# Token periods of a linear-attention layer: the turned output's copy earlier on ScalarE, the rank comparison later on VectorE

### Which function is being tuned?

```python
# x: (16, 2048, 1024); two layers, each x + layernorm(layer(layernorm(x)))
def attn(x, w_qkv, w_out):                 # layer 1: causal linear attention, 16 heads of 64
    q, k, v = split_heads(x @ w_qkv.T)
    q, k = elu(q) + 1, elu(k) + 1          # "phi"
    # for each token: S += k v^T; z += k; out = (S q) / max(z . q, 1e-6)
    return out @ w_out.T

def ffn(x, w_router, ...):                 # layer 2
    scores = x @ w_router
    _, idx = top_k(scores, 512)            # done here by ranks: how many scores are larger
    x_sel = x[idx]                         # softmax attention and a gated MLP on these tokens
    x_sel = x_sel + softmax_attention(rmsnorm(x_sel))
    x_sel = x_sel + (silu(h2 @ W1.T) * (h2 @ W2.T)) @ W3.T     # h2 = rmsnorm(x_sel)
    return x.at[idx].set(x_sel)
```

### Which lines change?

On VectorE, `rank_tile(n - 2)` moves from behind `x_shift` to behind the residual and the first phi of the period. On ScalarE, `turned_o(n)` comes ahead of the last three evictions (fourth q/k group and both v groups) in periods with n of 4 and more; with n below 4 the order stays.

```diff
@@ vector_program, loop over the periods
                 if n + 8 < 36:
                     x_shift(n + 8)
-                if n >= 2:
-                    rank_tile(n - 2)
                 if n >= 1:
                     ao_stats(n - 1, 0)
                 mask_A(n, 1)
@@
                     residual(n - 1)
                 for key in groups[:1]:
                     phi(key)
+                if n >= 2:
+                    rank_tile(n - 2)
                 normalise(n)
                 last_pair_state(n)
@@ scalar_program, loop over the periods
                 state_copy(n)
                 rest = groups[3 if n >= 4 else 0:]
-                for key in rest[:-1]:
-                    evict(key)
+                if n < 4:
+                    evict(rest[0])
                 turned_o(n)
-                for key in rest[-1:]:
+                for key in rest[1 if n < 4 else 0:]:
                     evict(key)
```

### Where does the old version spend its time?

How to read it: one execution, slowest core, us unless ns; L and a number is a source line. 1 busy time by engine, 2 the same in 40 slices (tenths; PEclk the granted TensorE clock), 3 DMA queues, 4 the chain that set the end, 5 groups by cost and what they waited for, 6 DMA issues and landing times.

```text
span 1223.2 us, 22484 instructions; the slowest of 8 cores (1212.7 to 1223.2 us)
## 1 busy us (share of the span) xinstructions
PE 1005.0 (82%) x6724; PEld 493.1 (40%) x6724; DVE 722.3 (59%) x1688; ACT 572.4 (47%) x1199; POOL 200.7 (16%) x501
## 2 busy tenths in 40 slices
PE   2698689999998889888878786396748879999994
PEld 1244344444444444444434343242323334444441
DVE  3434677888888877777786655853545630243343
ACT  2464446656565564645545232464545643333121
POOL 2000012212212121113214112120100011023000
PEclk9899889999999998979999988598969989999997
DMA  8960455455454544322445935469632439564011
GB/s 228 175 131 12 119 124 128 106 122 119 96 119 112 117 113 96 96 57 83 138 96 102 125 94 119 97 135 167 108 81 42 76 53 145 91 103 141 35 52 51
DMA packets 135205, 128.60 MB, mean 105 GB/s; under 512 B 106118, under 2 KB 106630, under 8 KB 134320
## 3 DMA queue, kind: packets, MB, share of 16 engines
q1 hardware_dynamic: 116688, 76.60, 28.5%
q0 software_dynamic: 17824, 50.33, 22.3%
q10 hardware_dynamic: 576, 0.24, 0.1%
HBM read 114.56 MB, written 20.97 MB: 111 GB/s over the span
## 4 chain that ended last, share of the span: by engine, by line
PE 50%; DVE 24%; issue 11%; ACT 7%; DMA 6%; DVEq 1%; ACTq 0%; POOL 0%; POOLq 0%; SPq 0%
PE pj L1510 12%; PE pj L1452 11%; PE pOO L1541 7%; PE pj L1460 5%; DMA arena<-arena 4%; DVE arena L775 3%; PE pj L1762 2%; DVE arena L735 2%; DVE arena L810 2%; PE pj L1494 2%; DVE arena L762 2%; PE pOO L1762 2%; PE pXY L1762 2%; DVE arena L724 2%; DVE arena L837 2%
## 5 line engine op out<-in xcount | busy, mean ns | idle before, releaser
L1452 PE MATMUL pj<-arena 128*128 128x512 bf16 x1280 | 295.3, 386 | 2.3 <-DVE arena L902 1.3
L1452 PEld LDWEIGHTS pj<-arena 128*128 128x128 bf16 x1280 | 123.5, 99 | 151.4 <-issue 13.7
L1510 PE MATMUL pj<-arena 128*128 128x512 bf16 (+1 forms) x704 | 160.2, 386 | 4.9 <-ACT arena L1223 1.9
L1460 PE MATMUL pj<-arena 128*128 128x512 bf16 x640 | 157.0, 394 | 1.2 <-ACT arena L1204 1.2
L1541 PE MATMUL pOO<-arena 128*128 128x512 bf16 x512 | 136.7, 416 | 21.8 <-ACT arena L1253 12.1
L724 DVE SCALAR_TENSOR_TENSOR arena<-arena 128x512 bf16<-128x512 f32 x128 | 86.2, 689 | 59.4 <-ACT arena L1182 59.1
L1510 PEld LDWEIGHTS pj<-arena 128*128 128x128 bf16 (+1 forms) x704 | 67.9, 99 | 90.0 <-issue 14.4
L1181 ACT ACTIVATE arena<-pj 128x512 f32<-128x512 f32 x128 | 76.0, 594 | 56.5 <-DVE arena L724 31.8
L518 POOL TENSOR_TENSOR arena<-arena 128x1 f32<-128x1 f32 x32 | 6.0, 189 | 532.9 <-DVE arena L758 532.9
L735 DVE TENSOR_TENSOR arena<-pXY,arena 128x512 bf16<-128x512 f32 x128 | 81.8, 680 | 18.5 <-PE pXY L1526 18.2
L1460 PEld LDWEIGHTS pj<-arena 128*128 128x128 bf16 x640 | 62.2, 101 | 74.4 <-issue 12.6
(11 more groups left out here) (193 smaller groups left out, 1528.6 us busy)
## 6 DMA issues: line engine op xcount, KB each, us to landing
arena<-x_in SPq DMA_DIRECT2D x64, 512.0 KB, 4.7
out<-arena SPq DMA_DIRECT2D x32, 512.0 KB, 3.0
arena<-w POOLq DMA_DIRECT2D x23, 256.0 KB, 5.1
arena<-w POOLq DMA_DIRECT2D x10, 512.0 KB, 11.9
arena<-w POOLq DMA_DIRECT2D x5, 1024.0 KB, 22.0
arena<-aqk POOLq DMA_DIRECT2D x16, 256.0 KB, 12.7
arena<-fqk POOLq DMA_DIRECT2D x16, 256.0 KB, 8.4
arena<-av POOLq DMA_DIRECT2D x2, 1024.0 KB, 29.6
```

The source lines that it names most:

```text
L1452: r = e.matmul(dst[:, 0:512], wa.c(key[2] * 1024 + k * 128, 128), xlnT.c(base + k * 512, 512), start=(k == 0), stop=(k == 7))
L1460: r = e.matmul(dst[:, 0:512], xlnT.c(base + k * 512 + (key[1] % 4) * 128, 128), wa.c(16384 + key[2] * 4096 + k * 512, 512), start=(k == 0) ...
L1510: r = e.matmul(dst[0:m, 0:512], src.c(a + k * m, m), xlnT.c(b * 4096 + k * 512, 512), start=(k == 0), stop=(k == 7))
```

### What were the times without the change?

| | before |
|---|---|
| median of three runs | 1227.14 us (1221.15 to 1227.57) |
| profiled execution: slowest core's span | 1223.2 us (cores from 1212.7) |
| TensorE busy (PE) | 1005.0 us, 82% |
| VectorE busy (DVE) | 722.3 us, 59% |
| ScalarE busy (ACT) | 572.4 us, 47% |
| GpSimd busy (POOL) | 200.7 us, 16% |
| granted TensorE clock, mean of core 1 | 0.930 |
| chain that ended last | PE 50%, DVE 24%, issue 11%, ACT 7%, DMA 6% |

### What was predicted before the run?

It took middle periods with a long rank comparison as bound by VectorE. Gains of 5 us (last four periods) and 4 (twelve long), less 2 (eight short), made about 7 us net: 1220.5 us, range 1211 to 1229.

### Faster or slower?

Change in run time: +2.2%.

| | before | after |
|---|---|---|
| median | 1225.05 us (1221.15 to 1227.57) | 1253.09 us (1250.67 to 1254.20) |
| ratio, 95% interval | | 1.0218 (1.0184 to 1.0251) |
| profiled execution: slowest core's span | 1223.2 us (core 1) | 1249.1 us (core 7) |
| TensorE, VectorE, ScalarE busy | 1005.0, 722.3, 572.4 us | 1014.9, 738.5, 574.4 us |
| granted clock, mean of that core | 0.930 | 0.914 |

The kernel became 2.2% slower; the median of the kernel before is now that of four runs. The whole loss lies in the periods. From the first to the last kept scores of the loop they take 577 to 585 us on the eight cores before and 603 to 607 us after; what follows takes 494 to 501 us before and 491 to 499 us after.

A forecast was written before the change was run, and what follows sets the result against it.

The forecast's parts named there:

- Nothing is added or removed: Middle periods with a long rank comparison: the change only reorders work; the moved comparison and its gaps take 3.1 us.
- Lets the statistics, the second mask and the residual run that much earlier ... some 2 us: VectorE, middle periods: with the comparison behind the residual, these run some 2 us earlier, as far as TensorE's projection lets them.
- The attention sums then wait no more: TensorE, middle period with a long comparison: its 1.39 us stand before the attention sums ends.
- The comparison fills the 0.51 us ... in which VectorE waited for those sums: VectorE, middle periods: the moved comparison fills its wait for the attention sums, 22.1 us over 18 periods.
- The schedule's net at full clock: Token periods: 0.3 us gained in each of twelve with long comparisons, 0.2 us given back in each of eight short ones.
- the sum itself: Whole kernel: 5 us from the last four periods, plus 4 from twelve long, less 2 from eight short; net about 7.
- Mostly in the last, light periods (up to 4.5 us each): TensorE's 23.6 us of waits for the residual lie mostly there; 1.2 us gained in each of the last four periods.
- Ends the 12.1 us in which TensorE waited for the copy, but the next projection then waits for the kept scores: Earlier copy on ScalarE: ends TensorE's copy wait; the new wait costs about 0.2 us a period where the comparison is short.
- The way to the other side that I named: Copy waits for turned output; ScalarE's fourth eviction 0.6 us later in 24 periods, delaying the next projection: 1234 us; slower 0.12.

### Why was the prediction wrong?

The forecast was 1220.5 us with a range of 1211 to 1229; the kernel took 1253.09.

The main cause: the rank comparison, moved behind the residual, no longer runs while VectorE waits for the output projection but stands on the path from the attention sums to the next projection. TensorE waits no more ahead of the attention sums and waits longer ahead of that projection. In periods 8 to 18 its idle time there grew from about 0.9 to about 1.95 us, its granted clock fell to half (no such time before, 30.7 us after), and these periods became 16.4 us longer. With four unread matmuls put into the idle time of each period the half clock was gone and the same periods took 209.7 us in place of 224.0, against 207.6 before: 14.3 us, about half of the whole loss of 28.0 us, is the price of the half clock in these periods, and 2.1 us is left. The whole kernel fell from 1253.1 to 1240.8 us by it.

A second cause was seen and not tested: in its new place the comparison meets an operation of GpSimd, and one of its short instructions lasts until that one ends (up to 1.2 us in place of 0.35, or 1.0 in place of 0.22). This is 15 us more of work on VectorE over all periods, 4.2 us of it in periods 8 to 18 and 2.8 in periods 4 to 7, where the kernel lost 1.5 us at full clock. No run moved the GpSimd operation, so how much of the loss hangs on it stays open.

The steps, one by one:

- "Nothing is added or removed", with a comparison of 3.1 us in its new place as in the old: no instruction was added, but 25 of the comparisons on each core became up to 0.8 us longer. The forecast had no term for this.
- "Lets the statistics, the second mask and the residual run that much earlier ... some 2 us": right at full clock only. In periods 8 to 18 the residual starts 9.2 us behind the kept scores before, 7.3 us with the change and the filled idle time, and 8.9 us with the change alone, as the slow projection takes the gain back. Even with the filling the sums are normalised no earlier than before (13.1 us behind the kept scores against 13.0).

- "The attention sums then wait no more": right for the middle. The 10.0 us that TensorE waited there for the residual between 195 and 475 us are gone.
- "The comparison fills the 0.51 us ... in which VectorE waited for those sums": right, but only half of the account. That wait fell from 46.4 to 5.4 us over all periods, and the wait of the statistics for the projection, which the comparison had filled until then, rose from 14.8 to 64.9 us. The exchange brought no gain even at full clock, and the second wait also grows with every slow projection.
- The schedule's net at full clock: 0.3 us gained in a long period, 0.2 lost in a short one. For single periods the sizes were near. The two periods with long comparisons that mostly stayed at full clock took 19.42 and 19.24 us against 19.49 and 19.62 (comparisons of 12 and 15 tiles, lengthened by 0.2 us and not at all); the short ones 4 to 7, with no half clock before or after, lost 0.2 to 0.6 us, 0.4 on average, and their comparisons were 0.5 to 0.8 us longer. With the clock held up by the filling, the periods 8 to 18 lost 2.1 us where I had counted about 3 gained: the net was small, with the wrong sign. The comparisons were 4.2 us longer there, so at most some 2 us of gain would be left without that (an estimate from these two numbers, not tested).
- **The step that failed is the sum itself: it took every matmul at its length of before and had no term for the granted clock.** The forecast took the later projection as 0.2 us a period, and its wait was 1 us longer, after which the first half of the projection took 3.1 to 3.5 us in nine of the eleven periods (medians of the cores; 1.89 before). This term alone does not make up the miss: with the clock held up in periods 4 to 18 the kernel still took 1240.8 us, outside the range. The sum also had 5 us of gain in the wrong place (next step) and no term for the lengthened comparison, and there is more half clock in the periods from 19 on; the shares of these are not separated. The trace of before could have warned: it has the half clock where TensorE waits more (8.9 us of it in periods 19 to 22), and none in the eleven periods with about 1 us of idle time.
- "Mostly in the last, light periods (up to 4.5 us each)", from which I took a gain of 5 us: wrong by misplacement, not by size. The waits of up to 4.5 us are in periods 1 to 3 (13.2 of the 23.6 us in three waits, the same after the change), where there is no long comparison to move. In the last four periods the kernel before has one such wait, of 0.6 us; there the comparison only delayed the normalisation, and they became 3.8 us longer, not 5 shorter.
- "Ends the 12.1 us in which TensorE waited for the copy, but the next projection then waits for the kept scores": right. With the copy alone moved the kernel took 1229.03 us, ratio 1.0038 (1.0002 to 1.0074), and periods 8 to 18 took 207.2 us in place of 207.6.
- The way to the other side that I named, the copy holding up the fourth eviction, is not what happened. The copy alone cost at most 0.7%; with the comparison alone moved the kernel took 1251.60 us, all of the loss. The path through last phi, kept scores and projection was the right one, but with the wrong half of the change at its head, and without the clock.

That the idle time is enough for the half clock, whatever makes it, was shown by itself: in the kernel before with nothing moved, one unread VectorE operation of 1.22 us ahead of the kept scores made periods 8 to 18 13 us longer (220.5 us, 27.3 at half clock); with the idle time filled on TensorE they took 211.5 us, without half clock.

What stays open: periods 19 to 22 lost 6.8 us by the medians of the cores. They have more half clock than before (15.2 against 8.9 us), but so do they with the copy alone (88.5 us against 84.1) and in the kernel before with matmuls added only up to period 18 (89.1 us). In the kernel before three of the eight cores, the slowest among them, already take 89.2 us with 18.0 at half clock, so for the slowest core the loss there is only 1.7 us. The change's own share is not separated. The 3.8 us of the last four periods go with the comparison (72.8 us with it alone moved, 67.8 with the copy alone); the trace shows 4.5 us more at half clock there and comparisons that are 2.3 us longer in sum, and no run filled the idle time there.

The Trainium skill (TensorE: Matmul & The Clock Gate, section Terms) puts the penalty of time spent at the lower rate at that time times one minus the ratio. By that, 30.7 us at half clock would cost an estimated 15.4 us. The periods' times with the idle time bare and filled differ by 14.3 us, so this case agrees within about 1 us.

### What carries over to other kernels?

Before an operation is moved out of the shadow of a wait, ask which wait it filled there and which it will fill in the new place; a wait that vanishes from one row can come back larger in another (here 41 us less on one row and 50 us more on another). When a change makes TensorE wait longer at one place of a loop, look at the granted clock as well as at the wait, and do so even where the sum of the waits stays the same: here one microsecond of idle time moved from one gap to another cost about 1.3 us in slow matmuls. Look also at what the other engines do at the new place: here an operation of 0.35 us became up to 1.2 us long beside one of GpSimd. If the wait can't be shortened, unread matmuls in it are a cheap test of whether the clock is what costs.

### What did the runs show of the hardware?

An idle time of 1.7 us or more ahead of the projection, in periods 4 to 18, was followed by 3.4 us at half clock in 200 of 304 cases (all cores of the whole change, of the comparison alone and of the later kept scores); an idle time of 1.4 us or less was never. The step isn't sharp. In the whole change idle times of 1.81 us in period 5 and 1.75 us in period 7 were followed by no drop, and in two periods with 1.98 and 1.91 us it came on few of the cores, while 1.82 us in period 10 brought it on all. With the comparison alone moved, 2.07 us in period 9 and 2.20 us in period 14 brought it on no core. So the length of the idle time alone does not decide it, and what else does is not shown. At half clock the projection's matmuls of 512 columns started every 0.43 us in place of 0.22.

A late start doesn't cost what it is late by. The same delay on VectorE (1.22 us, eleven times) cost about 0.45 us each with the clock held up and 1.3 us without.

A short VectorE instruction with two inputs in SBUF (128x128, 0.35 us, or 128x1, 0.22 us) that began while GpSimd worked on a tile of 1024 columns there (1.2 us) ended with it or within 0.15 us behind it in 200 cases in the kernel after. Where VectorE's had begun first, or within 0.1 us of GpSimd's, it kept its length, and in 69 cases GpSimd's came out longer instead (up to 1.35 us, as in the row at 283.55 us above). The comparison's long instruction (L837, up to 2.2 us, one tensor read) kept its length beside the same operation.
